# Fewer row-scatter columns and router products on unnormalized rows in a one-core graph layer

**Trace summary.** How to read it: one execution, slowest core, us unless ns; L and a number is a source line. 1 busy time by engine, 2 the same in 40 slices (tenths; PEclk the granted TensorE clock), 3 DMA queues, 4 the chain that set the end, 5 groups by cost and what they waited for, 6 DMA issues and landing times.

```text
span 2328.7 us, 50647 instructions
## 1 busy us (share of the span) xinstructions
PE 2080.0 (89%) x11974; PEld 1671.6 (72%) x11975; DVE 1133.8 (49%) x2127; ACT 1169.9 (50%) x2858; POOL 1380.0 (59%) x1399
## 2 busy tenths in 40 slices
PE   3999967899888889998888997669999999999997
PEld 2677755666666666666666674359999999999997
DVE  7987805565655565565656667462222222222221
ACT  6564545666666666666666665823333322222222
POOL 4706777777777777777777773014444444444443
PEclk9999988999999999999999998879999999999999
DMA  4010123333333333333333342666666666666663
GB/s 156 0 28 4 40 83 95 106 104 106 104 105 105 104 106 104 105 105 103 103 104 103 104 123 82 224 232 182 181 181 180 181 182 183 181 183 182 180 183 68
DMA packets 135357, 290.25 MB, mean 125 GB/s; under 512 B 28468, under 2 KB 76784, under 8 KB 135171
## 3 DMA queue, kind: packets, MB, share of 16 engines
q0 software_dynamic: 68736, 140.58, 24.2%
q1 hardware_dynamic: 66563, 149.00, 19.5%
HBM read 253.55 MB, written 34.37 MB: 124 GB/s over the span
## 4 chain that ended last, share of the span: by engine, by line
PE 56%; DVEq 13%; DVE 12%; issue 11%; POOL 6%; ACT 1%; DMA 1%; ACTq 0%; POOLq 0%; SPq 0%
PE B L1520 19%; PE B L1624 16%; PE B L1633 15%; POOL edge_rows L536 6%; DVE ACC L599 5%; DVEq L911 3%; DVEq L903 3%; PE B L1493 2%; DVEq L739 2%; DVE BIG L599 1%; ACT BIG L1187 1%; DVEq L910 1%; DVE W2A L599 1%; PE B L1612 1%; PE B L1562 1%
## 5 line engine op out<-in xcount | busy, mean ns | idle before, releaser
L553 POOL DMA_INDIRECT BIG<-table,W2A x848 | 802.3, 946 | 267.1 <-issue 227.6
L599 DVE TENSOR_TENSOR ACC<-ACC,B 128x512 f32 x848 | 583.3, 688 | 393.7 <-PE B L1520 277.9
L1187 ACT ACTIVATE BIG<-B,SMALL 128x128 f32<-128x128 f32 (+1 forms) x889 | 250.4, 387 | 531.1 <-PE B L1624 531.1
L1520 PE MATMUL B<-BIG,W2A 128*128 128x256 f32 x1696 | 418.6, 390 | 68.9 <-DVE ACC L599 58.1
L1520 PE MATMUL B<-BIG 128*128 128x256 f32 x1696 | 415.9, 389 | 38.9 <-DVE ACC L599 26.8
L1520 PEld LDWEIGHTS B<-BIG,W2A 128*128 128x128 f32 x1696 | 289.2, 189 | 174.2 <-issue 150.0
L1520 PEld LDWEIGHTS B<-BIG 128*128 128x128 f32 x1696 | 296.2, 190 | 150.4 <-issue 110.5
L1624 PEld LDWEIGHTS B<-BIG,W1A 128*128 128x128 f32 x3360 | 393.1, 193 | 9.9 <-DVE BIG L602 2.6
L1624 PE MATMUL B<-BIG,W1A 128*128 128x128 f32 x3360 | 394.0, 276 | 3.6 <-DVE BIG L602 3.6
L1633 PE MATMUL B<-W2A,BIG 128*128 x1680 | 381.8, 380 | 1.8 <-issue 1.1
L573 POOL DMA_INDIRECT out_dram<-BIG,SMALL x105 | 169.9, 1618 | 342.4 <-DVE BIG L602 324.7
(11 more groups left out here) (251 smaller groups left out, 1876.8 us busy)
## 6 DMA issues: line engine op xcount, KB each, us to landing
W1A<-in_w SPq DMA_DIRECT2D x105, 1024.0 KB
BIG<-table,W2A POOLq DMA_INDIRECT x848
W2A<-in_w SPq DMA_DIRECT2D x1, 8192.0 KB, 26.6
token_x<-BIG SPq DMA_DIRECT2D x24, 256.0 KB, 2.1
out_dram<-ACC SPq DMA_DIRECT2D x1, 6144.0 KB
W2A<-in_x SPq DMA_DIRECT2D x1, 3584.0 KB, 12.9
table<-ACC SPq DMA_DIRECT2D x2, 1792.0 KB, 8.8
W2A<-in_x SPq DMA_DIRECT2D x1, 2560.0 KB
```

The costliest lines, as they stand in the source:

```text
L553: pool.indirect_dma_start(G[h][:, u, :], None, table, bass.IndirectOffsetOnAxis(ap=dst_T[:, c:c + 1], axis=0)).then_inc(gath[h][u // 2], 16)
L599: return dve.tensor_tensor(o, a, b, op)
L1187: return nc.scalar.activation(o, i, fn, **kw)
L1520: last = mm(B[u][:, k * D:(k + 1) * D], OH[h % 2][:, u, k * P:(k + 1) * P], G[h][:, u, :], start=True, stop=True)
```

**Starting point.**

| quantity | value |
|---|---|
| median of 3 runs | 2330.55 us |
| profiled execution: its own time, its span | 2330.51 us, 2328.7 us |
| TensorE matmul busy | 2080.0 us (89%) |
| GpSimd busy | 1380.0 us (59%) |
| VectorE, ScalarE busy | 1133.8 us, 1169.9 us |
| share of the chain that ended last: the scatter of rows, line 536 | 6% |

**Computes.**

```python
xn  = layernorm(x)
h   = xn @ W                                   # 6250 x 256
dinv = rsqrt(degree)                           # from dst, self loops added
gnn = segment_sum(dinv[src]*dinv[dst]*h[dst], src)   # 100000 edges + loops
x   = x + gnn + linear_attention(xn)
xt  = layernorm(x)                # normalized once more inside the experts
logits = xt @ Wr + br                          # 8 experts, top 2, softmax of the two
x   = x + sum_e gate_e * (gelu((layernorm(xt)*g_e + b_e) @ W1_e + b1_e) @ W2_e + b2_e)
```

**Change tried.** Two parts of the kernel change. With at most 412 of a list's 512 rows in use, the first 25 columns of lanes 0 to 2 are copied (three DMAs) into spare rows of lane 3, whose row numbers are set to match, and the scatter leaves columns 0 to 24 out: 103 columns remain. Places that no row is scattered to now hold zero edges that point to 256 distinct zero rows of the table, in place of zeros. In the router, the weights are centred once (two small matmuls and two VectorE operations ahead of the middle stage), so TensorE transposes and multiplies `acc` itself and no longer waits for normalized rows; the later division of the logits is adapted. ScalarE normalizes the first 16 tiles between its copies, written out by GpSimd's queue, and VectorE normalizes the other 33 into a buffer in `W1A`, written out by SyncE's queue. The load of `b2` moves behind these.

```diff
+LIST_ROWS = (LANES * FULL + 1 + (ROW - 1) * NGR) // ROW          # 412
+MOVED = (LANES * NROWS - LIST_ROWS) // LANES                      # 25
+NORM_ACT = LGROUPS[1].stop                                        # 16
+NORM_FROM = 5
+ROOT_AT = (2, 6, 11, 14)
...
+        xs_late = grid(W1A, 0, NT - NORM_ACT, D)
...
@@ SyncE
-                         zeros.bitcast(I32).rearrange("p (m z) -> p m z", m=1).to_broadcast([P, CPAD * P // P // D, D])
+                         unused_rows.rearrange("p (m z) -> p m z", m=1).to_broadcast([P, CPAD * P // P // D, D])
...
+            sp.wait_ge(stage_ready, 1)
+            for k in range(LANES - 1):
+                sp.dma_start(keysI[0][(LANES - 1) * LISTS:P, ROW * MOVED * (k + 1):ROW * MOVED * (k + 2)],
+                             keysI[0][k * LISTS:(k + 1) * LISTS, 0:ROW * MOVED]).then_inc(rows_moved, 16)
...
-            for j in range(NPAIR):
-                n = min(2, NT - 2 * j)
-                sp.wait_ge(xs_ready, 2 * j + n)
-                sp.dma_start(token_x[2 * j * P:(2 * j + n) * P, :].rearrange("(t p) d -> p t d", p=P), xs2[j % 4][:, 0:n, :]
-                             ).then_inc(xs_out[j % 4], 16)
+            for j in range(NORM_ACT // 2, NPAIR):
+                a, b = 2 * j, min(2 * j + 2, NT)
+                sp.wait_ge(xs_late_ready, b - NORM_ACT)
+                sp.dma_start(token_x[a * P:b * P, :].rearrange("(t p) d -> p t d", p=P), xs_late[:, a - NORM_ACT:b - NORM_ACT, :]
+                             ).then_inc(xs_late_out, 16)
...
@@ GpSimd
+            for k in range(LANES - 1):
+                step, first = ((1, NROWS * k), (-1, NROWS * (k + 1) - 1))[k % 2]
+                ch.add(pool.iota(row_no[(LANES - 1) * LISTS:P, MOVED * (k + 1):MOVED * (k + 2)], pattern=[[step, MOVED]], base=first,
+                                 channel_multiplier=0, allow_small_or_imprecise_dtypes=True))
...
-            for r in range(NROWS):
+            for r in itertools.chain(range(LANES * MOVED, NROWS), range(MOVED, LANES * MOVED)):
+                if r == MOVED:
+                    pool.wait_ge(rows_moved, 16 * (LANES - 1))
                 pool.indirect_dma_start(edge_rows, ...)
...
+            for j in range(NORM_ACT // 2):
+                pool.wait_ge(xs_ready, 2 * j + 2)
+                pool.dma_start(token_x[2 * j * P:(2 * j + 2) * P, :].rearrange("(t p) d -> p t d", p=P), xs2[j % 4]
+                               ).then_inc(xs_out[j % 4], 16)
...
@@ VectorE
+            dve.wait_ge(wr_sum, 1)
+            for k in range(KD):
+                ch.add(dve.scalar_tensor_tensor(out=wr_s[:, k, :], in0=B[6][:, 0:E], scalar=-1.0 / D, in1=wr_s[:, k, :],
+                                                op0=ALU.mult, op1=ALU.add))
...
+            dve.wait_ge(norm2_ready, len(LGROUPS))
+            for t in range(NORM_ACT, NT):
+                ts(xs_late[:, t - NORM_ACT, :], acc[:, t, :], rstd2[:, t:t + 1], ALU.mult, nmr2[:, t:t + 1], ALU.add
+                   ).then_inc(xs_late_ready, 1)
             ch.link(dve.reciprocal(unscale, stat_root[:, 1, 0:NT]))
-            ch.link(tt(unscale, unscale, stat_root[:, 0, 0:NT], ALU.mult))
+            ch.link(tt(unscale, unscale, dinv, ALU.mult))
...
@@ ScalarE
+            for j in range(NPAIR):
+                transposed_x2(j)
+                if j > 0:
+                    transposed_logits(j - 1)
+                if j in ROOT_AT:
+                    roots(ROOT_AT.index(j))
+                if 0 <= j - NORM_FROM < NORM_ACT:
+                    normalized(j - NORM_FROM)
...
@@ TensorE
+            pe.wait_ge(router_in, 32)
+            for k in range(KD):
+                last = mm(B[6][:, 0:E], ones, wr_s[:, k, :], start=k == 0, stop=k == KD - 1)
+            last.then_inc(wr_sum, 1)
...
-            pe.wait_ge(router_in, 32)
+            pe.wait_ge(wr_ready, 1)
+            pe.wait_ge(added, BATCHES * STEPS * UNROLL)
+            pe.wait_ge(q_added, NT)
             def transpose_x2(j):
-                pe.wait_ge(xs_ready, 2 * j + n)
...
-                    last = nc.tensor.transpose(B[j % 4][...], xs2[j % 4][...], ident)
+                    last = nc.tensor.transpose(B[j % 4][...], acc[:, 2 * j + k // KD, ...], ident)
```

More of the change, by code:

```diff
@@ L13 @@
 from contextlib import ExitStack
+import itertools
 F32, BF16, I32, I16 = mybir.dt.float32, mybir.dt.bfloat16, mybir.dt.int32, mybir.dt.int16
@@ L52 @@
 NROWS = KEYS // ROW
+LIST_ROWS = (LANES * FULL + 1 + (ROW - 1) * NGR) // ROW
+MOVED = (LANES * NROWS - LIST_ROWS) // LANES
+assert D <= GN
 ROWS_MAX = (N_EDGES + (ROW - 1) * NGR * LISTS) // ROW
@@ L87 @@
 assert NGR <= 32 and UNROLL * 5 < 24
-assert all(g.stop % 2 == 0 for g in LGROUPS[:-1])
+assert all(g.stop % 2 == 0 for g in LGROUPS[:-1]) and NORM_ACT % 8 == 0 and NORM_FROM + NORM_ACT <= NPAIR
 assert PICKS % PC == 0 and PC % 2 == 0 and (PICKS // PC) % 2 == 1 and ST % 4 == 1
+assert REST <= LISTS and 0 < MOVED and LIST_ROWS >= (LANES - 1) * NROWS
 assert NT < STEPS and CHUNKS_MAX <= CHUNKS <= CPAD and PAD < 1 << CODE
@@ L231, in gps_layer @@
         sg0, sg1, sg01, lane, row_0, list_no, low_lane, bit0, from_1, from_2, from_3 = lane_cols[0:11]
+        unused_rows = piece(BIG, 5350, D, I32)
         chunk_g = BIG[0:CG, 5440:5440 + P]
@@ L324, in gps_layer @@
         hist_done, sums_done = sem("hist_done"), sem("sums_done")
-        stage_ready, scat = sem("stage_ready"), sem("scat")
+        stage_ready, scat, rows_moved = sem("stage_ready"), sem("scat"), sem("rows_moved")
         table_ready, table_out = sem("table_ready"), sem("table_out")
@@ L341, in gps_layer @@
         xs_ready, xs_out = sem("xs_ready"), [sem(f"xs_out{s}") for s in range(4)]
+        xs_late_ready, xs_late_out = sem("xs_late_ready"), sem("xs_late_out")
+        wr_sum, wr_ready = sem("wr_sum"), sem("wr_ready")
         pc_ready, pc_used, tokens_ps, slots_ready, zero_ready = sem("pc_ready"), sem("pc_used"), sem("tokens_ps"), sem("slots_ready"), sem("zero_ready")
@@ L403, in _ @@
             sp.dma_start(b1_s, b1).then_inc(lnb_in, 16)
-            sp.dma_start(b2_all, b2.rearrange("e (o n) -> o (e n)", o=1).to_broadcast([P, E * D])).then_inc(b2_in, 16)
             sp.wait_ge(cleared_edges, 16)
             sp.wait_ge(added, BATCHES * STEPS * UNROLL)
-            for j in range(NPAIR):
-                n = min(2, NT - 2 * j)
-                sp.wait_ge(xs_ready, 2 * j + n)
-                sp.dma_start(token_x[2 * j * P:(2 * j + n) * P, :].rearrange("(t p) d -> p t d", p=P), xs2[j % 4][:, 0:n, :]
-                             ).then_inc(xs_out[j % 4], 16)
+            for j in range(NORM_ACT // 2, NPAIR):
[3 more added lines that the diff above has]
+                             ).then_inc(xs_late_out, 16)
             sp.dma_start(W2A[:, :].rearrange("p (e c n) -> p e c n", e=E, c=KH),
@@ L422, in _ @@
             sp.wait_ge(slot_e_in, 16)
+            sp.wait_ge(xs_late_out, 16 * (NPAIR - NORM_ACT // 2))
+            sp.dma_start(b2_all, b2.rearrange("e (o n) -> o (e n)", o=1).to_broadcast([P, E * D])).then_inc(b2_in, 16)
             def expert_of(t):
@@ L453, in _ @@
             ch.add(pool.memset(zeros, 0.0))
+            ch.add(pool.iota(unused_rows, pattern=[[1, D]], base=NT * P, channel_multiplier=0))
             ch.sync()
@@ L518, in _ @@
             pool.sem_inc(bias3_ready, 1)
+            pool.wait_ge(cleared_edges, 16)
             pool.wait_ge(offsets_ready, 1)
             ch.link(pool.tensor_scalar(row_no, iota, sg0, row_0, ALU.mult, ALU.add))
+            for k in range(LANES - 1):
+                step, first = ((1, NROWS * k), (-1, NROWS * (k + 1) - 1))[k % 2]
+                ch.add(pool.iota(row_no[(LANES - 1) * LISTS:P, MOVED * (k + 1):MOVED * (k + 2)], pattern=[[step, MOVED]], base=first,
+                                 channel_multiplier=0, allow_small_or_imprecise_dtypes=True))
+            ch.sync()
             ch.link(pool.tensor_scalar(row_place, row_no, col[7][:, 0:1], None, ALU.add, ALU.bypass))
@@ L527, in _ @@
             pool.sem_inc(rows_ready, 1)
-            pool.wait_ge(cleared_edges, 16)
             for k, apart in enumerate(SWAPS):
@@ L534, in _ @@
             pool.wait_ge(stage_ready, 1)
-            for r in range(NROWS):
+            for r in itertools.chain(range(LANES * MOVED, NROWS), range(MOVED, LANES * MOVED)):
+                if r == MOVED:
+                    pool.wait_ge(rows_moved, 16 * (LANES - 1))
                 pool.indirect_dma_start(edge_rows, bass.IndirectOffsetOnAxis(ap=row_all[:, r:r + 1], axis=0),
                                         keysI[0][:, ROW * r:ROW * (r + 1)], None).then_inc(scat, 16)
-            pool.wait_ge(scat, 16 * NROWS)
+            pool.wait_ge(scat, 16 * (NROWS - MOVED))
             rows_by_chunk = edge_rows[0:CPAD * RPC, :].rearrange("(j p a) r -> p j (a r)", p=P, a=RPC)
@@ L554, in _ @@
                                         bass.IndirectOffsetOnAxis(ap=dst_T[:, c:c + 1], axis=0)).then_inc(gath[h][u // 2], 16)
+            for j in range(NORM_ACT // 2):
```

(26 more changed lines are left out.)

**Forecast.** The prediction saw TensorE idle in two stages, bounded by the row scatter (then the projection) and by the router's late start. It summed 2330.55 - 23 - 12 = 2295.5 us, less 1 to 2 us: 2294 us, between 2287 and 2303 us.

**Outcome.** Change in run time: -1.5%.

The kernel after takes 2294.66 us (median of 4 runs, 2294.37 to 2296.78) against 2330.26 us before: a ratio of 0.9848, 95% interval 0.9834 to 0.9862, or 35.6 us less. The profiled execution took 2294.72 us with a span of 2292.9 us, 35.8 us under the span of before.

The account below looks back on a forecast made before the run.

Parts of the forecast that it names:

- 25 columns are 33.6 us of scatter, of which only VectorE's wait of 23 us can be had: Row scatter before the middle stage: 25 fewer columns save 33.6 us, but the projection then limits, so about 23 us gained.
- The router's 25 pairs run without gaps from the last add on, 12 us earlier: Router: TensorE starts at about 1430.4 us, 25 x 1.77 = 44 us plus about 1.5 us to fill and empty; 12 us gained.
- ScalarE's lighter load is not what brings the gain: Router: ScalarE has less to do per pair, but the 12 us were counted from TensorE's earlier start at 1.77 us a pair.
- A shorter idle time ahead of the middle stage gives another 1 to 2 us: Before the middle stage: TensorE idles for less time, which may give another 1 to 2 us, taking 2295.5 to 2294 us.
- The way to the other side, gathers made slower by 256 distinct zero rows: Middle stage: 0.05 us more for each of 848 gathered chunks would cost 42 us, about 2336 us; chance of slower 0.02.

**Why the prediction was right.**

The main cause of the 35.6 us is that two waits are gone: VectorE no longer waits 23.05 us for the scattered rows ahead of the middle stage, so the last add into `acc` ends 22.59 us earlier, and TensorE starts on the router 0.09 us after that add in place of 9.22 us, which with a second halt gone gives 12.55 us. With the scatter's part alone the kernel took 2306.81 us, 23.7 us under the kernel before; the router's part brought the other 12.2 us.

- *25 columns are 33.6 us of scatter, of which only VectorE's wait of 23 us can be had.* Right in size and in reason. The scatter became 35.1 us shorter, VectorE's wait of 23.05 us vanished, and the last add into `acc` came 22.59 us earlier. What is cut off is seen as GpSimd's idle time of 15.45 us ahead of the first gather, ended by the last write of the table. With 25 more columns left out, this idle time grew to 54.40 us and the kernel took 2293.47 us as against 2294.66 us.
- *The router's 25 pairs run without gaps from the last add on, 12 us earlier.* Right: from the last add to the first operation on all logits it took 45.55 us, forecast as 44 + 1.5 us, against 58.10 us before. With TensorE's start held back until the first scales were known (8.01 us after the last add) the kernel took 2303.93 us, 9.3 us more, of which the trace puts 7.65 us into the router; the other 2.0 us arose ahead of it and stay open. The rest of the router's 12.55 us was read from the traces and not tested alone: before the change TensorE started 1.2 us later still, it halted a second time on normalized rows (1.92 us, up to 1447.12 us), and its matmuls around that halt were slower, 1.8 us in all, at a granted clock of 0.51 from 1447.0 to 1450.5 us.
- *ScalarE's lighter load is not what brings the gain.* Right. With 40 in place of 16 tiles normalized by ScalarE the kernel took 2298.15 us, 3.5 us more. TensorE kept its 1.76 us per pair until one buffer was written out late: it halted for 2.20 us, and its matmuls behind the halt were slower. The buffer was late while the experts' weights were loading, which that edit had moved 12 us ahead.
- *A shorter idle time ahead of the middle stage gives another 1 to 2 us.* This term failed; no run shows such a gain, and the last add came 22.59 us earlier, no more than the first gather's 22.72 us. For one thing the clock had fallen again although the gap was shorter: TensorE's first 16 matmuls of the middle stage took 6.74 us after the change and 5.35 us before (see the last section). For another it would have brought little: GpSimd's gathers run on from the first to the last with at most 0.7 us between two of them, 1065.5 us from the first start to the last after the change and 1064.7 us before, and TensorE's slower start left no mark on the stage's length (1072.45 and 1072.32 us). This is read from the traces; no run changed the clock alone. That the forecast was met within 0.7 us is in part luck: the choice of experts became 0.88 us shorter, which was not forecast, and the router gave 0.5 us more.
- *The way to the other side, gathers made slower by 256 distinct zero rows.* It did not happen: a gather took 949 ns after 946 ns, and from the first gather to the last add it took 1072.45 us after 1072.32 us.

What stays open: the 0.88 us in the choice of experts, and differences of 1 to 2 us between kernels in stretches that were the same in both.

**What to carry to other kernels.**

Before a stage on one engine is shortened, look for what else its consumer waits for: here 35 us less scatter were worth 23 us, because the consumer's own stream had a table to finish that ended 23 us before the rows came. And where a product waits for a normalization, see whether the normalization can be moved behind the product (centred weights, the scale put on the result): the engine then starts on the raw sums, and the statistics run beside it. Once a gap has been closed, a further cut on the same side gives nothing until the next waiter (here the projection and its table) is shortened: 25 more columns off the scatter moved the time by 1.2 us. A look at what comes right behind that waiter pays too. Here VectorE's unpacking of the first indices ended at 334.21 us, 1.0 us ahead of the first gather, so by an estimate from these starts a faster write of the table alone could give no more than that.

**What the runs showed of the hardware that I had not expected.**

TensorE's clock did not stay up over a shorter gap. Granted clock by stretch, before (first two lines) and after:

```profile
331.00:368.40 37.40, 4.49 (x19) 2.94 (x17) 10.62 (x30) 3.38 (x8) 24.00 (x25) 0.54 0.21 57
368.40:374.00 5.60, 5.56 (x20) 4.71 (x21) 2.11 (x4) 3.42 (x8) 4.26 (x5) 0.70 0.34 98
```

```profile
331.00:345.00 14.00, 5.07 (x21) 3.62 (x20) 10.46 (x32) 3.31 (x7) 7.65 (x8) 0.61 0.37 105
345.00:352.00 7.00, 6.90 (x19) 5.62 (x20) 2.09 (x4) 3.44 (x8) 5.47 (x6) 0.55 0.37 105
352.00:364.00 12.00, 11.86 (x60) 10.20 (x59) 9.02 (x15) 9.50 (x19) 8.95 (x11) 1.00 0.36 104
```

The columns are the stretch, its length, the busy time (and count) of TensorE, its weight loads, VectorE, ScalarE and GpSimd, the granted clock, and the DMA's share and GB/s. After the change TensorE was busy for 5.07 of 14 us ahead of the middle stage, and the clock over the next 7 us, which hold the first 16 matmuls, was 0.55: near its lower level, 1.2 GHz, for nearly all of them. Before the change it was 0.70 over the first 5.6 us. From 352 us on it is 1.00, and 16 such matmuls take 3.62 us. The Trainium skill (TensorE: Matmul & The Clock Gate, "Part 1: The HAM clock gate") has only two levels and calls the lower one the state of an idle array; the trace agrees so far as the means of these stretches lie between 0.54 and 1.00. The kernel's time shows no cost of it: the middle stage, which GpSimd's gathers fill, took 1072.45 us after 1072.32 us.

GpSimd's scatters were held up while VectorE scaled the table. GpSimd's timeline of the kernel after, and VectorE's:

```profile
279.87 0.96 POOL L562 DMA_INDIRECT edge_rows<-BIG  x1 [0.30 <-issue]
281.13 2.46 POOL L562 DMA_INDIRECT edge_rows<-BIG  x1 [0.30 <-issue]
283.90 3.50 POOL L562 DMA_INDIRECT edge_rows<-BIG  x1 [0.30 <-issue]
287.70 3.50 POOL L562 DMA_INDIRECT edge_rows<-BIG  x1 [0.30 <-issue]
```

```profile
280.74 9.63 DVE L630 TENSOR_TENSOR ACC<-ACC,SMALL 128x1792 f32<-128x1792 f32 x3
```

Three scatters of 2.46, 3.50 and 3.50 us stand beside three multiplications of 9.63 us in all (one of 2.02 us and two of 3.88 us, which the line puts together under the first one's shape), where a scatter otherwise takes 0.96 us. Each of the three ends 0.83 or 0.84 us after a multiplication has ended (282.76, 286.56 and 290.36 us). With 25 more columns left out the scatter was over at 278.4 us, before the multiplications began, and its 78 scatters took 961 ns on average, none of them over 1.1 us. The Trainium skill (SBUF — State Buffer, "SBUF: two separate sides") says that a VectorE operation with two inputs in SBUF and a GpSimd operation that reads SBUF exclude each other for the whole instruction; the trace agrees with it in these three. Before the change there was a fourth such pair, a scatter and a multiplication:

```profile
316.89 2.75 POOL L536 DMA_INDIRECT edge_rows<-BIG  x1 [0.30 <-issue]
```

```profile
315.72 3.09 DVE L599 TENSOR_TENSOR ACC<-ACC,SMALL 128x2816 f32<-128x2816 f32 x1 [25.20 <-ACT W1A L1187]
```

An unhindered scatter starts 1.26 us after the one before it, so 25 of them are 31.5 us of the 35.1 us by which the scatter shrank. The fourth pair, now gone, is 1.8 us of the rest, and a pause of 2.96 us ahead of the scatter at 332.72 us, gone as well, 2.7 us; against these the first of the three pairs cost 0.6 us more than before. What that pause was stays open.
